# Attention with mixture of experts: projections in the odd score banks, the finish per batch inside the loop, and the output projection in three float32r passes

**Profiler page.** One profiled execution on the slowest core, in us unless ns is written; L12 is line 12 of the kernel. 1 busy time (PEld: TensorE's weight loads), 2 busy tenths in 40 slices (PEclk: granted clock), 3 DMA queues, 4 the chain that ended last, 5 costly groups with the idle time before them and its releaser, 6 DMA issues. The chain is left out here.

```text
span 1341.4 us, 19580 instructions
## 1 busy us (share of the span) xinstructions
PE 1115.9 (83%) x6316; PEld 668.7 (50%) x6317; DVE 728.8 (54%) x1070; ACT 626.0 (47%) x1057; POOL 730.2 (54%) x525
## 2 busy tenths in 40 slices
PE   4142399999879999999999999999999999999840
PEld 3032388888645554455455454554545544544320
DVE  7663144444355555655565556665566655556338
ACT  2072255555445545545455455554454544544322
POOL 2277211111136676677666776666766666676733
PEclk9555699999989999999999999999999999999965
DMA  5063111111000001100001000010000100001132
GB/s 204 8 196 110 38 47 47 51 47 47 26 2 20 23 20 26 33 21 22 21 22 36 21 22 21 22 34 22 22 21 23 32 25 20 22 21 30 28 82 63
DMA packets 62199, 53.60 MB, mean 40 GB/s; under 512 B 11360, under 2 KB 49568, under 8 KB 62128
## 3 DMA queue, kind: packets, MB, share of 16 engines
q1 hardware_dynamic: 48240, 39.55, 10.7%
q0 software_dynamic: 4096, 8.40, 2.1%
q10 hardware_dynamic: 9792, 4.72, 1.1%
HBM read 20.13 MB, written 15.73 MB: 27 GB/s over the span
## 5 line engine op out<-in xcount | busy, mean ns | idle before, releaser
L445 DVE TENSOR_REDUCE nmax<-m_ps 128x2 f32<-128x1024 f32 x256 | 310.9, 1215 | 78.7 <-PE m_ps L335 78.7
L484 POOL TENSOR_TENSOR e_sum<-e_sum,e_sb 128x1024 f32<-128x1024 f32 x128 | 303.1, 2368 | 62.5 <-ACT e_sb L415 53.1
L415 ACT ACTIVATE e_sb<-st_ps 128x1024 f32<-128x1024 f32 x256 | 248.7, 1023 | 173.4 <-PE st_ps L329 173.4
L346 PE MATMUL o_ps<-e_sb,v_sb 128*64 128x512 f32 x1024 | 248.6, 606 | 0.0
L484 POOL TENSOR_TENSOR e_sum<-e_sb 128x1024 f32<-128x1024 f32 x64 | 153.1, 2392 | 103.3 <-ACT e_sb L415 102.6
L498 POOL TENSOR_TENSOR o_sb<-o_sb,r_rows 128x512 f32<-128x512 f32 x64 | 80.2, 1273 | 142.6 <-DMA r_rows<-r_inv 142.6
L335 PE MATMUL m_ps<-k_hi,q_hi 64*128 64x512 f32 x512 | 122.6, 470 | 39.3 <-DVE nmax L445 29.2
L451 DVE RECIPROCAL r_inv<-g_ps 128x256 f32<-128x256 f32 x64 | 111.9, 1750 | 54.4 <-PE g_ps L382 54.4
L435 ACT ACTIVATE shift<-m_ps 128x512 fp32r<-128x512 f32 x64 | 38.2, 598 | 182.6 <-PE m_ps L398 182.6
L1172 POOL CAST exp_pick<-block_rows 128x128 fp32r (+1 forms) x72 | 21.0, 293 | 180.1 <-PE exp_y_ps L1114 173.1
L346 PEld LDWEIGHTS o_ps<-e_sb,v_sb 128*64 128x64 f32 x1024 | 62.3, 136 | 112.8 <-issue 72.6
(11 more groups left out here) (213 smaller groups left out, 1922.0 us busy)
## 6 DMA issues: line engine op xcount, KB each, us to landing
r_rows<-r_inv SPq DMA_DIRECT2D x256, 64.0 KB, 2.0
x_rows<-nrm_zeros SPq DMA_DIRECT2D x8, 576.0 KB, 7.6
exp_x_blk<-x_rows SPq DMA_DIRECT2D x36, 128.0 KB, 2.1
y_rows<-exp_y_blk ACTq DMA_DIRECT2D x36, 128.0 KB, 1.8
wex_w_in<-in_w_v SPq DMA_DIRECT2D x16, 256.0 KB, 3.1
xn_rows<-in_x SPq DMA_DIRECT2D x4, 512.0 KB, 5.3
fin_x_in<-in_x SPq DMA_DIRECT2D x4, 512.0 KB, 7.0
out<-fin_out_sb SPq DMA_DIRECT2D x4, 512.0 KB, 3.2
```

What stands on the lines that cost most here:

```text
L346: last = nc.tensor.matmul(o_ps[rows], v_sb[:, p // NPAIR % 2, kc, c0:c0 + HD], e_sb[:, i % 4, head], start=kc == 0, stop=kc == 3)
L415: nc.scalar.activation(e_sb[:, i % 4], st_ps[:, s % 2 * 2:s % 2 * 2 + 2], ACT.Exp).then_inc(exp_done, 1)
L445: nc.vector.tensor_reduce(nmax[:, p % 2, qt, 0:P:HD], m_ps[:], axis=AX.X, op=ALU.max, negate=True).then_inc(max_done, 1)
L484: nc.gpsimd.tensor_tensor(e_sum[:, p % 4], first, e_sb[:, i % 4], ALU.add).then_inc(e_added, 1)
```

**Timings so far.**

| | before |
|---|---|
| median of 3 runs | 1341.55 us (1339.65 to 1346.11) |
| profiled execution, its span | 1343.14 us, 1341.4 us |
| PE, PEld, DVE, ACT, POOL busy | 1115.9, 668.7, 728.8, 626.0, 730.2 us |
| L445 DVE reduce nmax<-m_ps | 256 times, 1215 ns |
| L415 ACT exp of a tile | 256 times, 1023 ns |
| L484 POOL e_sum<-e_sum,e_sb | 128 times, 2368 ns |
| L407 PE output projection | 128 records, 67.1 us |
| L451 DVE reciprocal | 64 times, 1750 ns |
| mean granted clock | 0.928 |

**Computes.**

```python
# x: (8, 512, 128); 16 heads of 64; 8 experts of 512, two per token
xn = layernorm(x)
Q, K, V = xn @ Wq.T + bq, xn @ Wk.T + bk, xn @ Wv.T + bv      # per head
w = softmax(Q K^T * SCALE * adaptive_scale)                  # 512 x 512 per head
y = xn + ((w V) @ Wo.T + bo)
attn = (y - mean(y)) / sqrt(var(y) + 1e-5) * gamma + beta
ffn = sum over the two chosen experts of silu(xn W1.T + b1) W2.T + b2
out = x + attn + ffn
```

**Patch.** Both projections of pair p+2 go into the odd score banks (q into bank 2, k into bank 3), and so do the shift's transposes (bank 3), which leaves `g_ps` to the sums and the output projection, and `m_ps` to the maxima. VectorE takes q_lo in the first half and k_lo in the second, behind the third reduce. The output projection moves from the second half of odd pairs to the first half of even ones, behind the projections, with its two operands split into high and low float32r parts: ScalarE writes `o_hi`, VectorE `o_lo`. The values have three buffers of half a batch. The finish runs per batch in steps, one to seven pairs after the last pair of the batch, with rstd = exp(-0.5 ln(var + eps)).

```diff
+        o_hi, o_lo = sb("o_hi", [P, 2, N], F32R), sb("o_lo", [P, 2, N], F32R)
+        o_high, o_low = sem("o_high"), sem("o_low")
...
-        spare_ps = st_ps[:, 2]
+        q_ps, k_ps, v_ps, shift_ps, yT_ps = st_ps[:, 2], st_ps[:, 3], st_ps[:, 2], st_ps[:, 3], st_ps[:, 0]
...
+        def finishing(p, after):
+
+            b = (p - after) // NPAIR - 1
+            return b if (p - after) % NPAIR == 0 and 0 <= b < B else None
...
-                    below(pe, shift_ready, p + 1)
                 pe_maxima(pe, p + 1, s)
...
                     pe.wait_ge(q_low, p + 1)
                     pe.wait_ge(k_low, p + 1)
                 below(pe, exp_done, i - 1)
+                if h == 1:
+                    below(pe, y_copied, (p - 3) // NPAIR)
                 pe_scores(pe, p, s)
                 below(pe, exp_done, i)
                 if h == 0:
                     pe.wait_ge(v_ready, min(p + 8, PAIRS))
                 else:
                     pe.wait_ge(q_low, min(p + 3, PAIRS))
+                    pe.wait_ge(k_low, min(p + 3, PAIRS))
                 pe_scores(pe, p, s + 1)
...
             if h == 1 and p % 2 == 0 and pair_ok(p - 1):
                 pe.wait_ge(e_added, 3 * p)
-                pe.wait_ge(k_low, min(p + 3, PAIRS))
                 below(pe, y_added, (p - 2) // 2)
                 for n in range(4):
                     last = nc.tensor.matmul(g_ps[n * Q4:n * Q4 + Q4], ones[:], e_sum[:, (p - 2 + n // 2) % 4, n % 2], start=True, stop=True,
                                             tile_position=(0, n * Q4))
                 last.then_inc(r_mm, 1)
 
+            b = finishing(p, 3)
+            if h == 0 and b is not None:
+                pe.wait_ge(y_added, 4 * b + 4)
+                pe.wait_ge(exp_done, min(i + 1, 4 * PAIRS))
+                for qt in range(QT):
+                    last = nc.tensor.transpose(yT_ps[:, qt * P:qt * P + P], t.yacc[:, b * N + qt * P:b * N + qt * P + P], t.ident[:])
+                last.then_inc(yT_done, 1)
             if h == 0 and pair_ok(p + 2):
-                below(pe, exp_done, 4 * p + 2)
-                project(spare_ps, p + 2, 0).then_inc(q_mm, 1)
+                below(pe, exp_done, i + 2)
+                below(pe, q_low, p + 2)
+                project(q_ps, p + 2, 0).then_inc(q_mm, 1)
                 below(pe, k_low, p + 2)
-                if p % 2 == 0:
-                    below(pe, y_added, (p - 2) // 2)
-                else:
-                    below(pe, r_done, p - 1)
-                project(g_ps[:], p + 2, 1).then_inc(k_mm, 1)
+                project(k_ps, p + 2, 1).then_inc(k_mm, 1)
+            if h == 0 and p % 2 == 0 and pair_ok(p - 4):
+                pe.wait_ge(o_high, p // 2 - 1)
+                pe.wait_ge(o_low, p // 2 - 1)
+                for n in range(2):
+                    wh, wl = (t.wo[:, (p - 4 + n) % NPAIR, part] for part in range(2))
+                    nc.tensor.matmul(g_ps[:], wh, o_hi[:, n], start=n == 0, stop=False)
+                    nc.tensor.matmul(g_ps[:], wl, o_hi[:, n], start=False, stop=False)
+                    last = nc.tensor.matmul(g_ps[:], wh, o_lo[:, n], start=False, stop=n == 1)
+                last.then_inc(wo_mm, 1)
             if h == 1 and pair_ok(p + 1):
+                below(pe, exp_done, i + 2)
+                pe.wait_ge(k_low, min(p + 3, PAIRS))
                 pe.wait_ge(max_done, 4 * p + 8)
                 for qt in range(QT):
-                    last = nc.tensor.transpose(m_ps[:, 0, qt * P:qt * P + P], nmax[:, (p + 1) % 2, qt], t.ident[:])
+                    last = nc.tensor.transpose(shift_ps[:, qt * P:qt * P + P], nmax[:, (p + 1) % 2, qt], t.ident[:])
                 last.then_inc(shift_mm, 1)
             if h == 1 and pair_ok(p) and pair_ok(p + NPAIR):
-                pe.wait_ge(exp_done, i + 2)
-                values(spare_ps, p + NPAIR).then_inc(v_mm, 1)
-            if h == 1 and p % 2 == 1 and pair_ok(p - 2):
-                pe.wait_ge(o_ready, p - 1)
-                pe.wait_ge(k_low, min(p + 3, PAIRS))
-                for n in range(2):
-                    last = nc.tensor.matmul(g_ps[:], t.wo[:, (p - 3 + n) % NPAIR], o_sb[:, (p - 3 + n) % 4], start=n == 0, stop=n == 1)
-                last.then_inc(wo_mm, 1)
+                values(v_ps, p + NPAIR).then_inc(v_mm, 1)
...
         def act_half(act, p, h):
             j = (p + 2) % NPAIR
+            if h == 0 and p % 2 == 0 and pair_ok(p - 4):
+                act.wait_ge(o_ready, p - 2)
+                below(act, wo_mm, p // 2 - 2)
+                nc.scalar.activation(o_hi[:], o_sb[:, p % 4:p % 4 + 2], ACT.Copy).then_inc(o_high, 1)
             if pair_ok(p):
                 act_exp(act, 4 * p + 2 * h)
                 act_exp(act, 4 * p + 2 * h + 1)
             if h == 0 and pair_ok(p - 1):
                 act.wait_ge(pv_done, 4 * p)
-                below(act, wo_mm, (p - 5) // 2 + 1)
+                below(act, o_low, (p - 5) // 2 + 1)
                 nc.scalar.activation(o_sb[:, (p - 1) % 4], o_ps[:], ACT.Copy).then_inc(o_copied, 1)
+            b = finishing(p, 4)
+            if h == 1 and b is not None:
+                act.wait_ge(var_done, 4 * b + 4)
+                act.wait_ge(consts_set, 6)
+                nc.scalar.activation(rstd[:], mv[:, :, 1], ACT.Ln, bias=eps[:]).then_inc(log_done, 1)
+                act.wait_ge(log_done, b + 1)
+                nc.scalar.activation(rstd[:], rstd[:], ACT.Exp, scale=-0.5).then_inc(rstd_done, 1)
+            b = finishing(p, 3)
+            if h == 0 and b is not None:
+                act.wait_ge(yT_done, b + 1)
+                below(act, normed, b)
+                nc.scalar.activation(y_tok[:].rearrange("p c d -> p (c d)"), yT_ps, ACT.Copy).then_inc(y_copied, 1)
...
+        def dve_low(dve, p, low, high, psum, which, high_ready, low_ready):
+            j = p % NPAIR
+            dve.wait_ge(high_ready, p + 1)
+            nc.vector.scalar_tensor_tensor(low[:, p % 3], psum, t.bias_all[:, 2 * j + which:2 * j + which + 1], high[:, p % 3],
+                                           ALU.add, ALU.subtract).then_inc(low_ready, 1)
+
         def dve_half(dve, p, h):
-            j = (p + 2) % NPAIR
             if pair_ok(p + 1):
                 dve_maxima(dve, p + 1, 2 * h)
             if h == 0 and p % 2 == 1 and pair_ok(p - 2):
                 dve_reciprocal(dve, (p - 3) // 2, 1)
+            if h == 1 and pair_ok(p + 2):
+                dve_low(dve, p + 2, k_lo, k_hi, k_ps, 1, k_high, k_low)
+            if h == 1 and p % 2 == 0 and pair_ok(p - 4):
+                g, b = (p - 4) // 2, (p - 4) // NPAIR
+                dve.wait_ge(wo_mm, g + 1)
+                below(dve, y_added, g)
+                acc = t.yacc[:, b * N:b * N + N]
+                if g % 4 == 0:
+                    nc.vector.scalar_tensor_tensor(acc, g_ps[:], t.out_bias[:, 2:3], acc, ALU.add, ALU.add).then_inc(y_added, 1)
+                else:
+                    nc.vector.tensor_tensor(acc, g_ps[:], acc, ALU.add).then_inc(y_added, 1)
             if pair_ok(p + 1):
                 dve_maxima(dve, p + 1, 2 * h + 1)
             if h == 1 and p % 2 == 0 and pair_ok(p - 1):
                 dve_reciprocal(dve, (p - 2) // 2, 0)
+            if h == 0 and p % 2 == 0 and pair_ok(p - 4):
+                dve.wait_ge(o_high, p // 2 - 1)
+                below(dve, wo_mm, p // 2 - 2)
+                nc.vector.tensor_tensor(o_lo[:], o_sb[:, p % 4:p % 4 + 2], o_hi[:], ALU.subtract).then_inc(o_low, 1)
             if h == 0 and pair_ok(p + 2):
-                dve.wait_ge(q_high, p + 3)
-                nc.vector.scalar_tensor_tensor(q_lo[:, (p + 2) % 3], spare_ps, t.bias_all[:, 2 * j:2 * j + 1], q_hi[:, (p + 2) % 3],
-                                               ALU.add, ALU.subtract).then_inc(q_low, 1)
-                dve.wait_ge(k_high, p + 3)
-                nc.vector.scalar_tensor_tensor(k_lo[:, (p + 2) % 3], g_ps[:], t.bias_all[:, 2 * j + 1:2 * j + 2], k_hi[:, (p + 2) % 3],
-                                               ALU.add, ALU.subtract).then_inc(k_low, 1)
-            if h == 1 and p % 2 == 1 and pair_ok(p - 2):
-                g, b = (p - 3) // 2, (p - 3) // NPAIR
-                dve.wait_ge(wo_mm, g + 1)
-                below(dve, y_added, g)
-                acc = t.yacc[:, b * N:b * N + N]
-                nc.vector.tensor_tensor(acc, g_ps[:], acc, ALU.add).then_inc(y_added, 1)
+                dve_low(dve, p + 2, q_lo, q_hi, q_ps, 0, q_high, q_low)
+
+            b = finishing(p, 3)
+            if h == 1 and b is not None:
+                dve.wait_ge(y_copied, b + 1)
+                below(dve, var_done, 4 * b)
+                for c in range(QT):
+                    nc.vector.bn_stats(stats[:, c], y_tok[:, c]).then_inc(stats_done, 1)
+            b = finishing(p, 4)
+            if h == 0 and b is not None:
+                dve.wait_ge(stats_done, 4 * b + 4)
+                below(dve, normed, b)
+                for c in range(QT):
```

(184 more changed lines are left out.)

**Predicted.** TensorE was taken to bound the loop and a serial chain the tail. Terms +58, -16, -17 and +12 grow the loop by 37 us, the tail gives -29: +8 us, 1350 us, range 1325 to 1373.

**Effect.** Slower: a run takes 1.1% more time than it did.

The changed kernel takes 1357.08 us (median of 4 runs, 1353.96 to 1359.9) against 1341.26 for the kernel before (also 4 runs): ratio 1.0108, 95% interval 1.008 to 1.0135, slower by 15.8 us.

A forecast was written before the change was run, and what follows sets the result against it.

The forecast's parts named there:

- the late k_lo: Fourth key tile in the loop: it waits for k_lo behind the VectorE reduce, last maxima 0.7 to 1.0 us later per pair, +58 us.
- the output projection: In the loop: its move and split save -16 us by fast passes and about -17 us by waits that go.
- the finish inside the loop: Per batch in the loop: four transposes on TensorE and short VectorE passes ahead of k_lo, 1.5 us a batch, +12 us.
- the tail: After the loop: only the last batch's finish remains, a 14 us chain plus 2 for splitting the last o, -29 us.
- The route to a faster time: Fourth tile: early k_lo lets the last maxima's existing wait absorb half of the 58 us, 1321 us; chance of faster 0.26.
- faster passes: Output projection on TensorE: 1.98 us becomes six fast passes of 1.5 us, 32 times 0.5, -16 us.
- waits that go: TensorE in the loop: the projection's wait for GpSimd and the maxima's wait for the shift vanish, about -17 us.

**Why the prediction was right.**

The prediction was 1350 us, slower than before, and 1357.08 was measured, inside its range. It was a sum of four terms, and it named the right main one: +58 us for the late k_lo (measured +59.5), -33 for the output projection (-35), +12 for the finish inside the loop (about +22) and -29 for the tail (-28.8). The loop also began 2.0 us earlier, which no term names. The sum came out low because of the finish.

- **The main cause is k_lo, as forecast.** k is projected into the fourth key tile's bank, so that tile waits until VectorE has read k out of it to make its low part, k_lo, and VectorE did that only behind the third reduce. The forecast was that the last maxima of a pair come 0.7 to 1.0 us later, +58 us; the step from the third to the fourth maxima grew by 0.80 us in even and 1.06 in odd pairs, +59.5 over the loop. Taking k_lo ahead of the reduce, and nothing else, brought the changed kernel from 1357.08 to 1276.59 us. With the finish of seven batches left out in both, the same move is worth 57.8 us (1332.87 to 1275.12); the other 22.7 are a price of the finish, below. The route to a faster time, that the wait before the last maxima would absorb half of the delay, didn't come about: that wait was 0.40 us a pair, and the sum had already taken it off.
- **The output projection's move was right in total, not in its parts.** The forecast was -16 us for faster passes and -17 for waits that go, -33; the steps that it touches changed by -1.10 us per two pairs, -35. But the passes' term was too large: at the same place, the three float32r passes beat plain fp32 by 0.32 us per two pairs, 10 us and not 16. The other 25 came with the new place. That the two errors cancel is luck. And the 10 us were spent again: TensorE waits 9.6 us in the loop for o_lo, the low part of the projection's operand, a wait that the forecast didn't have, and with plain fp32 put back there the loop was 1.3 us shorter, not longer, and the kernel took 1351.85 us.
- **The finish inside the loop was under-estimated.** The forecast was 1.5 us a batch, +12, for four transposes on TensorE and for VectorE passes ahead of k_lo. That part was right, at 1.4 us: the pair with the transposes is 0.38 us longer, and the pair with the normalising passes 1.03 in the three batches where the clock holds there, by a longer wait for k_lo (2.4 us for 1.4). What the estimate left out is what these waits and passes set off: in the four batches where the clock falls that pair is 2.6 to 2.7 us longer, and in three the next pair, which waits for o_lo, is 3.3 to 4.6 us longer. Leaving out seven of the eight finishes shortened the loop by 27.0 us, 3.9 a batch. Of these, 7.2 are longer waits for k_lo (78.6 us in all without the seven finishes, 85.8 with them), 2.7 are the transposes, and 6.5 are longer waits for o_lo (3.1 without them, 9.6 with them), which VectorE makes beside GpSimd's passes of the finish. The rest, some 10 us, fits the granted clock: apart from the loop's first 6 us, it stands below 1.00 in six places, eleven stretches of 4 us, together about 20 us at the lower level, and it never does in the loop without the seven finishes. Half of that, some 10 us, is an upper estimate of the loss.
- **Most of that price hangs on the late k_lo.** With k_lo taken early, the kernel with the seven finishes and the one without them are 1.5 us apart (1276.59 and 1275.12), and the granted clock is 1.00 through the loop with them. The finish's own 1.4 us a batch are still there, 9.8 us; shorter even pairs, in which o_lo is waited for less, hide most of them.
- **The tail was right.** The forecast was -29 us for finishing one batch and not eight behind the loop, and the tail shrank by 28.8 (82.7 to 53.9 us); the last batch's chain was put at 14 us and took 14.4.

So the change loses by the place of k_lo: with k_lo early the loop is 844.0 us, 37 shorter than before the change, and the kernel is 4.8% faster than before. What the parts leave open: no run held the clock fixed, so the clock's share of the finish's 27 us is an estimate, and why o_lo is waited for less in one kernel than in the other wasn't tested.

**What to carry to other kernels.**

When a transfer buffer moves into a bank that the next product needs, the bank's last reader joins the critical path: give that reader a place in its engine's order ahead of anything long that isn't needed sooner; here a 0.74 us pass that stood behind a 1.22 us reduce, and not ahead of it, cost 58 us over 64 pairs by itself and 80 with the finish in the loop. Work moved into a loop is priced by what stands behind it in its engine's queue, and by what runs beside it: four passes of 1.11 us together cost TensorE 1.03 us a batch where GpSimd was idle and 2.9 to 3.9 us where it was not. A small difference between two whole kernels can be a balance of larger ones: compare them step by step before calling a piece of work free. Before moving a VectorE pass between SBUF tiles, look at what GpSimd does at the new place.

**What the hardware showed that was not expected.**

**VectorE beside GpSimd.** o_lo, a subtraction of two SBUF tiles, takes 1.23 us at its fastest and 5.14 at its slowest. VectorE and GpSimd in the changed kernel, timeline:

```profile
935.27 4.94 DVE L523 TENSOR_TENSOR o_lo<-o_sb,o_hi 128x1024 fp32r<-128x1024 f32 x1
940.14 0.74 DVE L497 SCALAR_TENSOR_TENSOR q_lo<-st_ps,bias_all,q_hi 128x512 fp32r<-128x512 f32 x1
```

```profile
934.52 0.98 POOL L560 DMA_INDIRECT picked_sb<-y_rows,token_rows  x1
935.52 2.39 POOL L555 TENSOR_TENSOR e_sum<-e_sb 128x1024 f32<-128x1024 f32 x1
937.86 1.26 POOL L600 TENSOR_TENSOR out_sb<-out_sb,rest 128x512 f32<-128x512 f32 x1
```

GpSimd's last addition ends at 939.12, and o_lo ends 1.09 us later, at 940.21, less than the 1.23 us that it takes at its fastest; so it seems to have done most of its work only behind GpSimd's. The four normalising passes showed the same when they were moved to the second half of the pair, 1.11 us with GpSimd idle and 6.03 beside its additions, while the reduce, which reads PSUM, keeps its 1.22 us. The Trainium skill, page "SBUF — State Buffer", section "SBUF: two separate sides", says that the two engines share a pair of ports that one instruction holds whole, for VectorE operations in a two-port mode, or with two SBUF inputs against a GpSimd operation that reads SBUF, and that whichever starts first gets it. The trace agrees with the lock, but not with the order as the profile tells it: o_lo is recorded from 935.27, ahead of the first addition's 935.52, and still ended behind both additions. So VectorE can lose to several GpSimd instructions in a row.

**The granted clock behind short waits.** In the kernel before, the clock is 1.00 from 384 us to the loop's end. After, TensorE waited 2.40 us for k_lo until 925.33 and 2.81 us for o_lo until 940.36, and the clock fell both times; it did not fall at a wait of 3.00 us for o_lo until 586.62 (stretches of 4 us; the third number from the right is the clock, 0.50 being 1.2 GHz and 1.00 being 2.4):

```profile
584.00:588.00 4.00, 1.39 (x6) 1.05 (x6) 3.13 (x2) 0.34 (x1) 1.37 (x2) 1.00 0.00 0
588.00:592.00 4.00, 2.86 (x22) 1.86 (x20) 2.48 (x3) 1.04 (x2) 1.25 (x1) 1.00 0.02 4
...
924.00:928.00 4.00, 2.67 (x14) 1.50 (x16) 2.39 (x3) 1.02 (x1) 2.62 (x3) 0.84 0.12 29
928.00:932.00 4.00, 4.00 (x17) 1.56 (x15) 0.01 (x1) 0.98 (x2) 3.86 (x2) 0.74 0.01 4
...
940.00:944.00 4.00, 3.64 (x10) 2.50 (x12) 0.90 (x3) 0.00 (x0) 0.00 (x0) 0.57 0.00 0
```

Behind the wait at 925.33 the value products took 3.62 us, and 1.94 in other pairs. The changed kernel's loop has ten waits of 2.40 to 3.00 us; the clock fell at six of them and stayed at 1.00 at four (those until 586.62, 692.5, 808.8 and 1047.8). At the waits of 1.1 to 1.4 us, one in nearly every pair, it stayed at 1.00. So waits of this length put the clock at risk, but the length alone doesn't decide; what else does stays open.

**Two table loads for each logarithm and exponential.** Each batch's ln and exp of four columns cost ScalarE two table loads of 1283 ns beside 298 and 205 ns of work. The Trainium skill, page "ScalarE: Activation LUTs", section "Table sets: the hidden batching unit", names a set that holds both functions, so that one load would do; here the trace shows two for each of the eight batches. In the loop they cost nothing that shows: the pairs that hold them take 15.4 us with the finishes and without.
